# A selective scan over image rows and columns: SyncE's queue reordered, loop body of four chunks, tails joined across sequences

**Profiler page.** One profiled execution on the slowest core, in us unless ns is written; L12 is line 12 of the kernel. 1 busy time (PEld: TensorE's weight loads), 2 busy tenths in 40 slices (PEclk: granted clock), 3 DMA queues, 4 the chain that ended last, 5 costly groups with the idle time before them and its releaser, 6 DMA issues.

```text
span 23113.0 us, 1356098 instructions
## 1 busy us (share of the span) xinstructions
PE 18051.9 (78%) x594632; PEld 15870.0 (69%) x594632; DVE 20053.5 (87%) x9234; ACT 14078.0 (61%) x26423; POOL 12046.2 (52%) x21038
## 2 busy tenths in 40 slices
PE   6777777777777777777777777777777777777777
PEld 5667666666666666666666676666666666666666
DVE  7888888888888888888888888888888888888888
ACT  5656666666666666666666666566666666666665
POOL 4555555555555555555555555555554555555555
PEclk8988888888888998898989889898988988988898
DMA  2222222222222222222222222222222222222222
GB/s 74 73 79 73 79 73 76 76 73 80 72 78 74 77 75 74 78 72 78 74 78 75 76 76 75 78 72 78 74 78 74 73 80 73 79 73 77 75 74 77
DMA packets 3602649, 1745.35 MB, mean 76 GB/s; under 512 B 1855058, under 2 KB 3530322, under 8 KB 3596387
## 3 DMA queue, kind: packets, MB, share of 16 engines
q1 hardware_dynamic: 3596386, 1653.43, 25.9%
HBM read 944.59 MB, written 707.79 MB: 71 GB/s over the span
## 4 chain that ended last, share of the span: by engine, by line
PE 33%; SPq 17%; issue 16%; DVE 14%; POOL 8%; DMA 6%; ACT 5%; DVEq 0%; POOLq 0%; ACTq 0%
DVE h L828 14%; PE in_ps L456 10%; PE y_ps L497 10%; DMA u_diag<-up_d 6%; SPq L352 5%; SPq L379 5%; PE arg_ps L483 5%; SPq L358 3%; PE fr_ps L527 3%; SPq L374 3%; PE in_ps L469 2%; PE fr_ps L569 1%; ACT decay L640 1%; POOL dt_part L992 1%; PE fr_ps L563 1%
## 5 line engine op out<-in xcount | busy, mean ns | idle before, releaser
L828 DVE TENSOR_TENSOR_SCAN h<-decay,in_ps 128x1024 f32<-128x1024 f32 x8192 | 19793.7, 2497 | 2862.8 <-PE in_ps L469 2797.6
L640 ACT ACTIVATE decay<-arg_ps 128x1008 f32<-128x1008 f32 x8198 | 8757.1, 1068 | 8782.8 <-PE arg_ps L483 8695.5
L456 PE MATMUL in_ps<-u_diag,b_lhs 128*128 128x64 bf16 x131072 | 5655.1, 199 | 4344.0 <-DMA u_diag<-up_d 1967.7
L456 PEld LDWEIGHTS in_ps<-u_diag,b_lhs 128*128 128x128 bf16 x131072 | 4835.4, 102 | 5209.8 <-DVE h L828 2195.1
L497 PE MATMUL y_ps<-h,w_y 128*32 128x64 f32 x262144 | 5649.3, 238 | 29.3 <-DVE h L828 21.2
L497 PEld LDWEIGHTS y_ps<-h,w_y 128*32 128x32 f32 x262144 | 4558.3, 118 | 226.3 <-DVE h L828 22.2
L483 PE MATMUL arg_ps<-dt_rhs,a_diag 32*128 32x64 bf16 x131168 | 3525.9, 195 | 391.4 <-ACT first_a L641 341.7
L483 PEld LDWEIGHTS arg_ps<-dt_rhs,a_diag 32*128 32x128 bf16 x131168 | 2514.7, 96 | 1144.8 <-ACT first_a L641 503.4
L951 POOL TENSOR_TENSOR conv<-conv,lnv 128x512 f32<-128x512 f32 x774 | 1038.3, 1341 | 2853.7 <-ACT conv L705 2714.2
L469 PE MATMUL in_ps<-first_b,ident_b 128*128 128x8 bf16 x49152 | 2483.3, 171 | 0.6 <-POOL first_b L892 0.6
L881 POOL TENSOR_TENSOR first<-first_a,carry 128x64 f32<-128x64 f32 x2016 | 819.1, 406 | 3058.7 <-ACT first_a L641 2881.1
(11 more groups left out here) (99 smaller groups left out, 16417.1 us busy)
## 6 DMA issues: line engine op xcount, KB each, us to landing
up_d<-u_part SPq DMA_DIRECT2D x2056, 256.0 KB, 3.4
u_diag<-up_d SPq DMA_DIRECT2D x8200, 64.0 KB, 3.2
dt_rhs<-dt_d SPq DMA_DIRECT2D x4112, 64.0 KB
dt_d<-dt_part SPq DMA_DIRECT2D x1542, 64.0 KB, 2.2
b_lhs<-bp_d SPq DMA_DIRECT2D x514, 128.0 KB, 5.0
xt<-in_x SPq DMA_DIRECT2D x516, 64.0 KB
bp_d<-b_part SPq DMA_DIRECT2D x2056, 16.0 KB
res<-in_x SPq DMA_DIRECT2D x256, 64.0 KB, 2.4
```

What stands on the lines that cost most here:

```text
L456: nc.tensor.matmul(in_ps[:, k % 2, b, :, n * TB:(n + 1) * TB].rearrange("p j (t z) -> p t j z", z=2), b_lhs[:, r, (k // VU) * TB + n, :], ...
L640: nc.scalar.activation(decay[:, k % NDEC, :, :, 1:TS], arg_ps[:, :, :, 1:TS], ACT.Exp)
L828: nc.vector.tensor_tensor_scan(h[:, g % 2, :, :, u].rearrange("p a t -> p (a t)"), decay[:, k % NDEC, :, :, :].rearrange("p b j t -> p (b ...
```

**Old kernel.**

- Time, median of 3 runs: 23001.28 us (22990.02 to 23011.97)
- Profiled execution, own time: 23114.85 us
- Profiled execution, span: 23113.0 us
- Mean granted TensorE clock: 0.895
- VectorE busy: 20053.5 us (87%)
- TensorE matmuls busy: 18051.9 us (78%)
- TensorE weight loads busy: 15870.0 us (69%)
- ScalarE busy: 14078.0 us (61%)
- GpSimd busy: 12046.2 us (52%)
- DMA engines, mean busy share for the main queue: 25.9%
- VectorE's scans (8192): busy 19793.7 us, idle before them 2862.8 us

**Task.**

```python
def _mamba(xm, W_in, conv_w, conv_b, W_x, W_dt, b_dt, A_log, D_param, W_out):
    xc, z = jnp.split(jnp.einsum('bld,ed->ble', xm, W_in), 2, axis=-1)      # 512 channels each
    xc = _silu(causal_depthwise_conv4(xc, conv_w) + conv_b)
    dt, Bm, Cm = jnp.split(jnp.einsum('bld,ed->ble', xc, W_x), [16, 16 + 64], axis=-1)
    dt = jax.nn.softplus(jnp.einsum('blr,dr->bld', dt, W_dt) + b_dt)
    A = -jnp.exp(A_log)                                                      # 512 x 64
    # per token: h = exp(dt*A) * h + (dt*xc) * B ;  y = sum_s h * C
    y = _selective_scan(xc, dt, A, Bm, Cm, D_param)
    return jnp.einsum('bld,od->blo', y * _silu(z), W_out)

x_norm = _layernorm(x, ln1_w, ln1_b)
xm = concat([x_norm by rows, x_norm by columns])     # 8 sequences of 4096 tokens
y = _layernorm(_mamba(xm, ...), ln2_w, ln2_b)
out = x + y1 + y2                                    # y2 turned back
```

**Modification.** SyncE stores the parts of B at k == 13 instead of k == 16, ahead of dt's stores at k == 15, and loads dt's first half at k == 17 instead of k == 16; the `step` part of k == 17 precedes its `front` part, so u_diag's load for the last quarter comes ahead of that dt load. GpSimd and ScalarE form B's parts one or two steps earlier. The loop body holds four chunks instead of two. The tail of a sequence's last chunk is done inside the first chunk of the next sequence, and only the very last tail stands alone; the first pair of sequences is written out ahead of the loop over pairs. ScalarE's `set_w` at k == 4 moves into the tail for all chunks but the very first.

```diff
--- before.py
+++ after.py
@@ -37,6 +37,7 @@
 NDEC = 8
 AHEAD = 6
 NWEIGHTS = 17
+UNROLL = 4
 
 
 class Count:
@@ -245,21 +246,32 @@
                 eng.sem_inc(k.sem, k.per)
 
         def run(eng, seq_start, early, front, prime, step, tail, orders=(None,)):
-
-
-            def chunk(c, r, q, order, first=False, before_last=False, last=False):
+            many = len(orders) > 1
+
+            def chunk(c, r, q, order, first=False, before_last=False, last=False, bare=False):
                 for k in range(STEPS):
-                    step(c, r, k, first, last)
-                    if not first:
+                    step(c, r, k, first, last, bare)
+                    if first and not bare:
+                        tail(c - 1, 1 - r, NQ - 1, k, order - 1 if many else None, drained=False)
+                    elif not bare:
                         tail(c - 1, 1 - r, q - 1, k, order, drained=False)
-                    front(c + 1, 1 - r, k, opens=first)
+                    front(c + 1, 1 - r, k, opens=bare)
                     if before_last or last:
-                        early(c + 2, int(last), k, order + 1 if len(orders) > 1 else None, begins=before_last)
+                        early(c + 2, int(last), k, order + 1 if many else None, begins=before_last)
                     else:
                         early(c + 2, q + 2, k, order, begins=False)
-                if last:
-                    for k in range(STEPS):
-                        tail(c, r, q, k, order, drained=True)
+
+            def sequence(c0, order, bare=False):
+                chunk(c0, 0, 0, order, first=True, bare=bare)
+                chunk(c0 + 1, 1, 1, order)
+                with eng.Fori(0, (NQ - 4) // UNROLL) as j:
+                    for i in range(0, UNROLL, 2):
+                        c = eng.snap(j * UNROLL + (c0 + 2 + i))
+                        q = eng.snap(j * UNROLL + (2 + i)) if many else None
+                        chunk(c, 0, q if many else 0, order)
+                        chunk(c + 1, 1, q + 1 if many else 0, order)
+                chunk(c0 + (NQ - 2), 0, NQ - 2, order, before_last=True)
+                chunk(c0 + (NQ - 1), 1, NQ - 1, order, last=True)
 
             for k in range(STEPS):
                 early(0, 0, k, 0, begins=True, opens=True)
@@ -267,19 +279,14 @@
                 front(0, 0, k, opens=True)
                 early(1, 1, k, 0, begins=False)
             prime()
-            with eng.Fori(0, NSEQ // len(orders)) as turn:
+            for order in range(len(orders)):
+                sequence(order * NQ, order, bare=order == 0)
+            with eng.Fori(1, NSEQ // len(orders)) as turn:
+                seq_start(turn)
                 for order in range(len(orders)):
-                    seq = turn * len(orders) + order
-                    c0 = eng.snap(seq * NQ)
-                    seq_start(turn)
-                    chunk(c0, 0, 0, order, first=True)
-                    chunk(c0 + 1, 1, 1, order)
-                    with eng.Fori(1, NQ // 2 - 1) as j:
-                        c = eng.snap(seq * NQ + j * 2)
-                        chunk(c, 0, j * 2, order)
-                        chunk(c + 1, 1, j * 2 + 1, order)
-                    chunk(c0 + (NQ - 2), 0, NQ - 2, order, before_last=True)
-                    chunk(c0 + (NQ - 1), 1, NQ - 1, order, last=True)
+                    sequence(eng.snap((turn * len(orders) + order) * NQ), order)
+            for k in range(STEPS):
+                tail(NSEQ * NQ - 1, 1, NQ - 1, k, 3, drained=True)
 
         block = ctx.enter_context(nc.Block())
 
@@ -330,19 +337,20 @@
             sp.wait_ge(a_loaded, 16 * 2 * 2 * UG)
             sp.sem_inc(weights_loaded, 16)
 
-            images = {"this": 0}
+            images = {"this": 0, "next": 1 % NB, "last": 0, "end": NB - 1}
 
             def token_rows(image, order, q, i):
 
                 view = image.rearrange("b i j c -> (b i) j c")
-                b, at = images["next" if order == 2 else "this"], q * RT + i
-                if order == 1:
+                b, at = images[{2: "next", -1: "last", 3: "end"}.get(order, "this")], q * RT + i
+                if order % 2 == 1:
                     return view[bass.ds(b * N1 + at, 1), :, :].rearrange("a b c -> (a b) c")
                 return view[bass.ds(b * N1, N1), bass.ds(at, 1), :].rearrange("a b c -> a (b c)")
 
             def seq_start(turn):
                 images["this"] = sp.snap(turn)
                 images["next"] = sp.snap((turn + 1) % NB)
+                images["last"] = sp.snap(turn - 1)
 
             def load_u(r, half):
                 for t in range(TB):
@@ -367,17 +375,18 @@
                                      token_rows(x, order, q, i)).then_inc(x_loaded.sem, 16)
 
             def front(c, r, k, opens):
+                if k == 13:
+                    sp.wait_ge(b_rests.sem, b_rests.all(c))
+                    for pair, (_, part) in enumerate(PAIRS):
+                        sp.dma_start(bp_d[r, pair].rearrange("t n s -> n t s"),
+                                     b_part[:, part, :]).then_inc(b_stored.sem, 16)
                 if k == 15:
                     sp.wait_ge(dt_rests.sem, dt_rests.all(c))
                     for part in range(3):
                         for s in range(NS):
                             sp.dma_start(dt_d[r, part, s].rearrange("(k p) t -> p k t", p=P),
                                          dt_part[:, part, :, s * TS:(s + 1) * TS]).then_inc(dt_stored.sem, 16)
-                if k == 16:
-                    sp.wait_ge(b_rests.sem, b_rests.all(c))
-                    for pair, (_, part) in enumerate(PAIRS):
-                        sp.dma_start(bp_d[r, pair].rearrange("t n s -> n t s"),
-                                     b_part[:, part, :]).then_inc(b_stored.sem, 16)
+                if k == 17:
                     read = now(sp, arg_ready.at(c - 1, VU - 1))
                     sp.wait_ge(dt_stored.sem, dt_stored.all(c))
                     sp.wait_ge(arg_ready.sem, read)
@@ -403,7 +412,7 @@
                     sp.wait_ge(arg_ready.sem, arg_ready.all(c - 1))
                     load_dt(r, 1)
 
-            def step(c, r, k, first, last):
+            def step(c, r, k, first, last, bare):
                 if k in (1, 9, 17):
                     sp.wait_ge(outer_ready.sem, outer_ready.at(c, k - 2))
                     load_u(r, (k + 7) // 8)
@@ -414,12 +423,12 @@
                     sp.wait_ge(o_stored.sem, o_stored.all(c - 1))
                     for i in range(RT):
                         sp.dma_start(res[i * N1:(i + 1) * N1, :],
-                                     token_rows((x, mid)[order], order, q, i)).then_inc(res_loaded.sem, 16)
+                                     token_rows((x, mid)[order % 2], order, q, i)).then_inc(res_loaded.sem, 16)
                 if k == 31:
                     sp.wait_ge(zeroed, 1)
                     sp.wait_ge(o_ready.sem, o_ready.all(c))
                     for i in range(RT):
-                        sp.dma_start(token_rows((mid, out)[order], order, q, i),
+                        sp.dma_start(token_rows((mid, out)[order % 2], order, q, i),
                                      o_sb[i * N1:(i + 1) * N1, :]).then_inc(o_stored.sem, 16)
 
             run(sp, seq_start, early, front, lambda: None, step, tail, orders=("by columns", "by rows"))
@@ -668,15 +677,15 @@
                 for k in range(AHEAD):
                     exps(0, k)
 
-            def step(c, r, k, first, last):
-                if k == 4 and first:
+            def step(c, r, k, first, last, bare):
+                if k == 4 and bare:
                     set_w(c, r, 0)
                 if k == 20:
                     copy_y(c, 0)
                     set_w(c, r, 1)
                 if k == 24:
                     copy_yT(c, 0)
-                if k != 4 or first:
+                if k != 4 or bare:
                     exps(c, k + AHEAD)
 
             def early(c, q, k, order, begins, opens=False):
@@ -749,12 +758,13 @@
                     act.wait_ge(cd_copied.sem, cd_copied.all(c))
                     act.wait_ge(b_stored.sem, b_stored.all(c - 1))
                     nc.scalar.activation(b_part[:, 0, :], b_sb[:, :], ACT.Copy).then_inc(b_rounded.sem, 1)
+                if k == 11:
+                    act.wait_ge(b_rests.sem, b_rests.at(c, 0))
+                    nc.scalar.activation(b_part[:, 1, :], b_sb[:, :], ACT.Copy).then_inc(b_rounded.sem, 1)
                 if k == 12:
                     act.wait_ge(dt_ready.sem, dt_ready.all(c))
                     act.wait_ge(dt_stored.sem, dt_stored.all(c - 1))
                     nc.scalar.activation(dt_part[:, 0, :, :], dt_sb[:, :, :], ACT.Copy).then_inc(dt_rounded.sem, 1)
-                    act.wait_ge(b_rests.sem, b_rests.at(c, 0))
-                    nc.scalar.activation(b_part[:, 1, :], b_sb[:, :], ACT.Copy).then_inc(b_rounded.sem, 1)
                 if k == 14:
```

(6 more changed lines are left out.)

**Predicted.** VectorE's 8192 scans set the pace, 19793.7 of 23001.28 us, so only idle time could go: 1540 + 300 + 120 = 1960 us, giving 21040; about 110 back gives 21150 us, with 8 chances in 10 for 20750 to 21850.

**Outcome.** The kernel now needs 7.1% less time.

The changed kernel takes 21370.43 us (median; 21334.04 to 21391.14) against 23003.9 us (22990.02 to 23011.97) for the kernel before on the same chip: a ratio of 0.9289, 95% interval 0.9273 to 0.9305. That is 1633 us less. 21150 us had been predicted, a gain of about 1850 us.

A forecast was written before the change was run, and what follows sets the result against it.

The forecast's parts named there:

- The main cause: SyncE's queue, u_diag's last-quarter loads: issued earlier, they remove the whole scan wait of about 6 us in 256 chunks, 1540 us.
- The step that failed: Next chunk's first u loads, behind u_part's stores (6 us): some chunks wait about a microsecond; with the clock, about 110 us back.
- the fear that fewer pauses would lower the clock: TensorE, with fewer pauses, may be granted a lower clock; counted within the about 110 us given back.
- The loop body: Loop returns: the body of four chunks drops 56 of 112, at about 5.5 us each, 300 us.
- The tails: Sequence ends: a drained tail holds scans 11.87 us, about 17 us in all; seven of eight go, 120 us.
- The rival: Next chunk's first product: saved wait reappears whole, and longer body makes returns dearer; near 23100 us, chance of slower 0.03.

**Why the prediction was right in sign and size, and a little too low.**

**The main cause: the u load came in time.** The prediction held that TensorE stood for u_diag's last quarter once per chunk, because SyncE issued eight B stores and eight dt loads first, and that about 6 us per chunk would go. Scan 24 of a chunk's 32 (numbered from 0) is the first that needs this quarter. Before, it began 8.74 us after scan 23, averaged over 248 chunks; after, 2.18 us. That is 6.56 us in 256 chunks, 1679 us, against 1540 predicted: the prediction had its 6 us from one chunk, which waited a little less than the mean. With SyncE's old order put back into the changed kernel, the ratio to the kernel before went from 0.9289 to 0.9834, and scan 24 waited again. The new order is worth 1254 us of the 1633 gained.

**The step that failed: what comes back at the chunk boundary.** The prediction put 110 us on the u loads of the next chunk coming late and on the clock. The difference between 1679 us won at scan 24 and 1254 us for the whole order is about 425 us, and the traces have it directly: scans 0 to 5 of a chunk together take 18.43 us, and 16.71 us with the old order put back, which is 439 us over 255 chunks. In plain chunks (behind neither a loop return nor a sequence's start) scan 0 went from 2.18 us before the change to 3.16 us after the scan before it, scan 2 from 2.90 to 3.67, scan 4 from 2.49 to 2.79. The microsecond that the prediction allowed "some chunks" at the first scan was about the mean of all plain chunks, and the next scans added as much again. TensorE's wait for u_diag was not removed but cut, from 1967.7 us to 562.2 us, and moved.

The place was foreseen and the size was not. The prediction gave u's stores 6 us, as in the trace of the kernel before, where u's load stood between them and dt's. Directly behind dt's load the numbers are different: by the medians over all chunks two B loads took 4.73 us instead of 2.63, and u's stores 8.05 us instead of 5.61, 4.5 us more ahead of a load that by the prediction's own sum had half a microsecond to spare (landed near 1718.5, asked for near 1719). With u's load put back between dt's and B's, the two took 2.38 and 5.77 us and scan 0 came after 2.18 us. With seven of dt's eight loads left out, they took 1.28 and 5.88 us, scan 0 again came after 2.18 us, and the ratio fell from 0.9289 to 0.9111, which is 409 us, nearly the whole give-back. That run does not part two effects: the two lines issue 5.6 us faster, and the missing loads themselves free the queue for another 3.7 us.

Part of that give-back is the clock, a part that no run priced. In one chunk of the changed kernel TensorE waited 1.90 us for u_diag, until 1445.08; behind the wait its 16 outer-product matmuls took 0.91 us and the exponents' 0.61 us, where they had taken 0.64 and 0.40 just ahead of it, and the granted clock from 1445 to 1450 us was 0.53, against 0.97 in the 49 us before (the windows view; 0.5 would be 1.2 GHz throughout). The Trainium skill, "TensorE: Matmul & The Clock Gate", section "What's actually happening", has the throttled state as the default that activity releases; the trace agrees as far as the clock fell behind a wait and was back at 1.00 from 1455 us on. In the 15 us around a plain chunk's first scan (from 3 us ahead of its start) the clock was at the lower level for 6.7 us on average where that scan had waited (144 chunks), and for 2.7 us where it had not (55), by the clock records. Over the whole run the time at the lower level fell from 4836 to 2781 us, worked out from the clock records, so the fear that fewer pauses would lower the clock was wrong: it rose from 0.895 to 0.935.

**The loop body: somewhat high as a price, wrong as a sum.** The prediction took 5.5 us for a return and 300 us for 56 of them. Without SyncE's new order the body of four brought 232 us, give or take 50 (ratio 0.9935 to 0.9834), 4.1 us for a return. With the new order it brought only about 83 us (0.9325 to 0.9289), with the same uncertainty, as the return and the wait for u stand at the same scan and overlap: behind a return a chunk is then 1.5 us longer than a plain one, where it had been 5.2 us longer before. Which of the two is told first decides its share; the shares 150, 232 and 1254 us add up to the gain because they were taken in that order, each on top of the last.

**The tails: right.** About 17 us for each of seven joins, 120 us, was predicted; the tails alone, with B's parts rounded a step or two earlier, gave a ratio of 0.9935, or 150 us, give or take 38. A sequence's first chunk had taken 105.01 us against 87.13 for a plain one, and took 84.02 against 82.24 after.

**The rival.** The prediction's strongest way to be wrong held that the wait would reappear whole at the next chunk's first product. Its mechanism was real and worth about a quarter of what was won at scan 24. What kept it small, by the sum of the rows, is that the u loads of the next chunk depend on u's stores and not on B's, and B's stores had left that stretch altogether: 5.6 us less there, against the 4.5 us of slower issues.

**Why neither neighbour of this order is better.** Measured beside the change's 0.9289: with dt's load ahead of u's the boundary is clean, but scan 24 waits 2.8 us again, since u's load then stands behind dt's issues (4.3 us) and behind the 1.8 us for which dt's load waits for dt's stores to land; the ratio is 0.9378. With dt's load behind u's stores the boundary is clean too, but in the chunk read dt lands 8.9 us after its last issue, scan 27 comes 9.31 us after scan 26, and the ratio is 0.9869. Behind both stands the dt block itself: 128 packets of 4096 bytes that take about 11 us, two at a time, whatever is issued ahead of them, so that the last ends about 8 us after the last issue. The Trainium skill, "DMA: Bandwidth & Descriptors", section "Why a DMA increments its semaphore by 16 and not by 1", says that such a DMA runs on the largest number of engines up to 16 that divides the slowest dimension of both access patterns. The source of dt's load has b, of size 2, outermost, and the trace agrees: two packets at a time, and a busy share of 0.12 while they are issued. That B's load is slow because it must queue on those two engines is the reading that fits all runs and is not shown, as a dt load spread over all engines was not run.

**What to carry to other kernels.**

When a stall ends in a queue of DMA issues, take from the trace how long each block needs to move, not only to issue: a block that issues in 4 us and moves for 11 us on two engines charges whatever is put right behind it. An issue time read from the old order holds only as long as the same neighbour stands in front, so price a reordering by the slack that the next deadline has, and expect part of the gain back there. Two waits that end at the same instruction are worth less than their sum: the longer loop body was worth 232 us without the new order of the queue and 83 us once another wait stood at its place.

**What the runs showed of the hardware.**

- A block of DMAs that moves two packets at a time also slows the issue of the DMAs right behind it. B's loads of 128 KB took 1928 ns each to issue behind dt's block, 776 ns with u's loads between, and landed in 8.2 us instead of 4.9.
- TensorE's clock fell behind a wait of 1.90 us: from 1445 to 1450 us, right behind it, the granted clock was 0.53, and 0.79 for the 5 us after those, with TensorE busy for 4.77 and 4.83 us of each 5.
- A return of a loop with two chunks in its body (some 9000 instructions of TensorE) put 3.1 us between two scans, 5.33 against 2.18 us from start to start, and some 5 us on the whole chunk (92.29 against 87.13).
